# Second layer's attention to the context: four heads to a 128-row tile of 32-row slots, keys on the partitions

**Trace summary.** The page is one execution under the profiler, slowest core; times in us unless marked ns, Lnnn a source line. Parts: engine busy times, 40 slices in busy tenths (PEclk is TensorE's granted clock), DMA queues, the critical chain, the costliest instruction groups (busy, mean ns, idle before and its releaser), DMA issues. The chain is left out here.

```text
span 897.1 us, 15513 instructions; the slowest of 8 cores (885.7 to 897.1 us)
## 1 busy us (share of the span) xinstructions
PE 797.7 (89%) x5674; PEld 465.5 (52%) x5674; DVE 484.6 (54%) x942; ACT 430.1 (48%) x892; POOL 198.9 (22%) x394
## 2 busy tenths in 40 slices
PE   7998989999989999898799988999888898689875
PEld 5555643333344444444555566666565666456653
DVE  5566588888444688876677623124353215333421
ACT  1221258888855567763178861203436111660640
POOL 1003355665250001000487410020010001001000
PEclk9999999999985799999999989999999997779996
DMA  8300000000000000000001523030070405000000
GB/s 232 90 1 1 0 2 2 3 1 2 2 0 1 2 1 1 1 1 0 8 16 22 168 98 127 14 93 1 1 257 1 155 0 166 1 1 1 0 1 15
DMA packets 15369, 33.42 MB, mean 37 GB/s; under 512 B 7744, under 2 KB 11360, under 8 KB 14656
## 3 DMA queue, kind: packets, MB, share of 16 engines
q1 hardware_dynamic: 14720, 30.95, 11.0%
q10 hardware_dynamic: 576, 1.48, 0.6%
HBM read 31.02 MB, written 0.33 MB: 35 GB/s over the span
## 5 line engine op out<-in xcount | busy, mean ns | idle before, releaser
L1769 DVE TENSOR_REDUCE max_all<-units 128x4 f32<-128x1024 f32 (+1 forms) x120 | 144.1, 1202 | 35.2 <-PE units L1591 19.6
L1739 ACT ACTIVATE l0s_statistics_E<-units,scalars 128x512 f32<-128x512 f32 x160 | 105.5, 691 | 20.3 <-PE units L1614 19.3
L2083 ACT ACTIVATE l0s_apply_E<-units,scalars 128x1024 f32<-128x1024 f32 x80 | 88.0, 1117 | 31.7 <-PE units L1973 31.3
L2171 DVE TENSOR_SCALAR l0s_apply_E_int<-l0s_apply_E 128x1024 bf16<-128x1024 f32 x80 | 57.3, 716 | 38.6 <-ACT l0s_apply_E L2083 34.7
L1614 PE MATMUL units<-l0s_statistics_shifted,arena 32*128 32x256 bf16 x320 | 59.5, 271 | 9.0 <-ACT l0s_statistics_E L1739 8.9
L1200 PE MATMUL units<-l0s_wqkv_sb,project_turned 128*128 128x320 f32 x192 | 58.3, 447 | 1.4 <-DVE project_turned L1032 1.4
L1739 ACT ACTIVATE l0c_statistics_E<-units,scalars 120x512 f32<-120x512 f32 x80 | 51.9, 689 | 15.1 <-PE units L1611 14.9
L1627 PE MATMUL units<-l0s_statistics_E,l0s_statistics_ones 128*32 128x256 f32 x640 | 50.9, 391 | 0.7 <-ACT l0s_statistics_E L1739 0.4
L1200 PEld LDWEIGHTS units<-l0s_wqkv_sb,project_turned 128*128 128x128 f32 x192 | 35.2, 193 | 20.4 <-issue 7.6
L538 ACT ACTIVATE arena<-units,l_bias 128x104 f32<-128x104 f32 (+2 forms) x112 | 36.8, 384 | 14.4 <-DVE l_bias L595 14.4
L2001 PE MATMUL units<-l0s_apply_E_int,l0s_apply_V 128*32 128x256 bf16 x320 | 35.0, 303 | 6.8 <-DVE l0s_apply_oT L2115 3.5
(11 more groups left out here) (408 smaller groups left out, 1582.0 us busy)
## 6 DMA issues: line engine op xcount, KB each, us to landing
arena<-in_l0f_w SPq DMA_DIRECT2D x1, 3840.0 KB, 15.7
weights<-in_l1f_w SPq DMA_DIRECT2D x1, 3840.0 KB, 15.1
x_sb<-in_x SPq DMA_DIRECT2D x1, 1600.0 KB, 7.7
arena<-in_l0f_w SPq DMA_DIRECT2D x1, 1600.0 KB, 18.9
weights<-in_l1f_w SPq DMA_DIRECT2D x1, 1600.0 KB, 18.3
arena<-in_l_wo SPq DMA_DIRECT2D x1, 1600.0 KB, 8.6
l0s_wqkv_sb<-in_l0s_wqkv ACTq DMA_DIRECT2D x3, 480.0 KB, 7.2
ctx_blocks<-l0c_statistics_k_rows SPq DMA_DIRECT2D x28, 37.5 KB, 2.0
```

The lines of the kernel that those rows point to most:

```text
L1739: nc.scalar.activation(E[0:key_parts, m % E_UNITS, 0:cols], exp_bank(m)[0:key_parts, 0:cols], ACT.Exp, scale=S[0:key_parts, SCORE:SCORE + ...
L1769: nc.vector.tensor_reduce(G.max_all[:, i * HALVES:(i + 1) * HALVES, AT_ONCE * p:AT_ONCE * (p + 1)] .rearrange("p t h -> p h t"), scores_of ...
L2083: nc.scalar.activation(E[0:kk, n % BUFFERS], unit(n)[0:kk, :, 0:KT * N], ACT.Exp, scale=S[0:kk, SCORE:SCORE + 1]).then_inc(exp_ready.sem, 1)
L2171: nc.vector.tensor_scalar(E_int[0:kk, n % BUFFERS].rearrange("p a n -> p (a n)"), E[0:kk, n % BUFFERS].rearrange("p a n -> p (a n)"), MAGI ...
```

**Starting point.**

- time before, median of 3: 894.43 us (894.12 to 897.13)
- profiled execution, its own time: 898.91 us
- its span on the slowest core (core 3): 897.1 us
- spans of the eight cores: 885.7 to 897.1 us
- busy over the span: PE 797.7 us (89%), ACT 430.1 us (48%), DVE 484.6 us (54%), POOL 198.9 us (22%)
- stage `l1s`, first to last work: 593.8 to 648.7 us
- stage `l1c`: 648.9 to 697.7 us
- stage `l1f` begins: 698.0 us

**Reference program.**

```python
def _ln(x, g, b):
    m = jnp.mean(x, axis=-1, keepdims=True)
    v = jnp.mean(jnp.square(x - m), axis=-1, keepdims=True)
    return (x - m) * jax.lax.rsqrt(v + EPS) * g + b

def _attn(x, ctx, wq, wk, wv, wo, bo, heads):
    b, n, _ = x.shape                 # 8, 256, 320
    j = ctx.shape[1]                  # 120 here
    dh = wq.shape[1] // heads         # 16
    scale = dh ** (-0.5)
    q = (x @ wq).reshape(b, n, heads, dh).transpose(0, 2, 1, 3)
    k = (ctx @ wk).reshape(b, j, heads, dh).transpose(0, 2, 1, 3)
    v = (ctx @ wv).reshape(b, j, heads, dh).transpose(0, 2, 1, 3)
    sim = jnp.einsum('bhid,bhjd->bhij', q, k) * scale
    a = jax.nn.softmax(sim, axis=-1)
    out = jnp.einsum('bhij,bhjd->bhid', a, v)
    return out.transpose(0, 2, 1, 3).reshape(b, n, heads * dh) @ wo + bo

# second block
h1 = _ln(x, n1_g, n1_b)
x = _attn(h1, h1, q1, k1, v1, o1_w, o1_b, heads) + x          # "l1s"
h2 = _ln(x, n2_g, n2_b)
x = _attn(h2, context, q2, k2, v2, o2_w, o2_b, heads) + x     # "l1c": the change
h3 = _ln(x, n3_g, n3_b)
...                                                           # "l1f": feed forward
```

**Change tried.** The stage `l1c` is no longer built by `attention_phase` but by a new `context_slots_phase`. Each head has a slot of 32 rows, four heads to a tile, five tiles. Row 16 of a slot holds one in the keys; the negated maxima are written into column 16 of each slot of a padded tile, turned, and added to the queries, so that a second product of keys and queries gives the scores less their maximum with keys on the partitions. One exponential takes a tile of four heads, and one product with values and a column of ones gives sums and outputs. Keys and values are projected from the context straight from `ctxT`, ahead of the norm's transposes. The function has a second form (`two`) that this kernel does not call. `WARM_KEYS` is 8, `WARM_SLOTS` 16, `WARM_SLOTS_TURNED` 4.

```diff
+def context_slots_phase(nc, G, name, scale, segments):
...
+        KEYS_AT, PITCH = 4, 128
+        keys_place = lambda c0, c1: G.psum[:, KEYS_AT * 512:KEYS_AT * 512 + QT * PITCH] \
+            .rearrange("p (j n) -> p j n", n=PITCH)[:, :, c0:c1]
+        queries_at = [6, 7, 3, 2, 6]
+        query_place = lambda j: bank(queries_at[j], 0, N)
+        values_place = lambda s: bank(2 + s, 0, C)
+        largest_place = bank(7, 0, N)
+        sums_place = lambda s: bank(6, s * N, (s + 1) * N)
+        outs_place = lambda j: [bank(2 + j % 2, s * N, (s + 1) * N) for s in range(len(segments))]
+        rows_place = lambda k: bank([7, 0, 1][k], 0, N)
...
+            @block.gpsimd
+            def _(g):
+                if two:
+                    P.wait_loads(g)
+                nc.gpsimd.memset(S.V[:, :, :, :], 0.0).then_inc(S.values_zeroed, 1)
+                nc.gpsimd.memset(S.largest[:, :, :, :], 0.0).then_inc(S.zeroed, 1)
+                g.wait_ge(S.values_zeroed, 1)
+                if two:
+                    for s in range(2):
+                        last = nc.gpsimd.tensor_scalar(S.V[:, s, :, ROW], S.V[:, s, :, ROW], key_mask[:, s:s + 1],
+                                                       None, ALU.add)
+                    last.then_inc(S.values_zeroed, 1)
+                    g.wait_ge(x_in_psum, 2)
+                else:
+                    nc.gpsimd.memset(S.V[:, :, :, ROW:ROW + 1], 1.0).then_inc(S.values_zeroed, 1)
+                    norm.gpsimd(g, 0)
+                    g.wait_ge(*norm.xn_ready.at(0, HALVES))
+                S.gpsimd_bias(bo)
...
+                def keys():
+                    for j in range(QT):
+                        for w, (k0, k1) in zip(wk, segments):
+                            for k, ck in enumerate(XKS):
+                                last = nc.tensor.matmul(keys_place(k0, k1)[:, j], w[0:ck, k, j * 128:(j + 1) * 128],
+                                                        G.ctxT[0:ck, k, k0:k1], start=k == 0, stop=k == len(XKS) - 1,
+                                                        skip_group_check=True)
+                    last.then_inc(keys_projected, 1)
+                def values(s):
+                    for k, ck in enumerate(XKS):
+                        last = nc.tensor.matmul(values_place(s)[0:M], G.ctxT[0:ck, k, :], wv[s][0:ck, k, :],
+                                                start=k == 0, stop=k == len(XKS) - 1)
+                    last.then_inc(values_projected, 1)
+                def queries(*js):
+                    for j in js:
+                        for k in range(2):
+                            nc.tensor.matmul(query_place(j), wq[:, k, j * 128:(j + 1) * 128], x_turned[:, k, :],
+                                             start=k == 0, stop=False, skip_group_check=True)
+                    for n, j in enumerate(js):
+                        r = 0 if two else n * TAIL
+                        last = nc.tensor.matmul(query_place(j), wq[r:r + TAIL, 2, j * 128:(j + 1) * 128],
+                                                x_turned[r:r + TAIL, 2, :], start=False, stop=True,
+                                                tile_position=(r, 0), skip_group_check=True)
+                    last.then_inc(queries_projected, 1)
+                def scores(j, first):
+                    if first:
+                        pe.wait_ge(half_scored, j + 1)
+                    elif j:
+                        pe.wait_ge(S.max_ready, j)
+                        pe.wait_ge(queries_copied, j)
+                    for t in range(HALVES):
+                        for c in (first, first + 2):
+                            r, at = c * SLOT, c * N + t * PITCH
+                            last = nc.tensor.matmul(G.psum[:, at:at + M], S.qT[r:r + SLOT, j, t * 128:(t + 1) * 128],
+                                                    S.kT[r:r + SLOT, j, :], start=True, stop=True,
+                                                    tile_position=(r, 0), skip_group_check=True)
+                    last.then_inc(S.scores_ready if first else half_scored, 1)
+                def largest(j):
+                    pe.wait_ge(S.max_ready, j + 1)
+                    if j:
+                        pe.wait_ge(S.shifted, j)
+                    else:
+                        pe.wait_ge(queries_copied, 1)
+                    S.tensor_largest(pe, j, largest_place)
+                def shifted_scores(j, first):
+                    if first:
+                        pe.wait_ge(half_shifted, j + 1)
+                    else:
+                        pe.wait_ge(S.shifted, j + 1)
+                        if j:
+                            pe.wait_ge(S.exp_ready, j)
+                    for c in (first, first + 2):
+                        r, at = c * SLOT, KEYS_AT * 512 + c * N
+                        last = nc.tensor.matmul(G.psum[0:M, at:at + N], S.kT[r:r + SLOT, j, :],
+                                                S.shiftedT[r:r + SLOT, j, :], start=True, stop=True,
+                                                tile_position=(r, 0), skip_group_check=True)
+                    last.then_inc(S.turned_scores if first else half_shifted, 1)
+                def sums_and_outs(j):
+                    pe.wait_ge(S.exp_ready, j + 1)
+                    if j:
+                        pe.wait_ge(S.sums_read, j)
+                    else:
+                        pe.wait_ge(values_copied, 1)
+                        pe.wait_ge(S.values_zeroed, 2)
+                        pe.wait_ge(queries_copied, QT - 1)
+                    for s in range(len(segments)):
+                        for c in range(PER_TILE):
+                            r = c * SLOT
+                            last = nc.tensor.matmul(sums_place(s)[r:r + SLOT, :], S.V[0:M, s, j * PER_TILE + c, :],
+                                                    S.E[0:M, j % 2, c, :], start=True, stop=True,
+                                                    skip_group_check=True)
+                    last.then_inc(S.summed, 1)
+                def outs(j):
+                    if j >= 2:
+                        pe.wait_ge(S.normed, j - 1)
+                    S.tensor_outs(pe, j, outs_place(j))
+                P.warm_bank(pe, 0, WARM_SLOTS)
+                if two:
+                    x_transposes()
+                P.wait_loads(pe)
+                keys()
+                if two:
+                    pe.wait_ge(x_ready, 2)
+                else:
+                    values(0)
+                    P.warm_bank(pe, 0, WARM_KEYS)
+                    norm.transpose(pe, 0, (0, 1), bank(6)).then_inc(norm.turned_in_psum.sem, 1)
+                    norm.transpose(pe, 0, (2,), bank(7)).then_inc(norm.turned_in_psum.sem, 1)
+                    P.warm_bank(pe, 0, WARM_SLOTS_TURNED)
+                    pe.wait_ge(*norm.turned_ready.at(0, 2))
+                queries(0)
+                queries(1, 2)
+                pe.wait_ge(keys_copied, 1)
+                pe.wait_ge(first_queries_copied, 1)
+                scores(0, 0)
+                scores(0, 1)
+                if not two:
+                    pe.wait_ge(values_copied, 1)
+                queries(3, 4)
+                largest(0)
+                scores(1, 0)
+                if two:
+                    pe.wait_ge(queries_copied, 3)
+                    values(0)
+                scores(1, 1)
+                if two:
+                    values(1)
+                for j in range(QT):
+                    if j + 2 < QT:
+                        scores(j + 2, 0)
+                    shifted_scores(j, 0)
+                    if j + 2 < QT:
+                        scores(j + 2, 1)
+                    else:
+                        sums_and_outs(j - 1)
+                    shifted_scores(j, 1)
+                    if j + 1 < QT:
+                        largest(j + 1)
+                    if 1 <= j < QT - 2:
+                        sums_and_outs(j - 1)
+                    if j >= 2:
+                        outs(j - 2)
+                pe.wait_ge(S.normed, 2)
+                S.tensor_rows(pe, 0, rows_place(0))
+                outs(3)
+                sums_and_outs(4)
+                S.tensor_products(pe, wo, (0,))
+                outs(4)
+                pe.wait_ge(S.normed, 4)
+                S.tensor_rows(pe, 1, rows_place(1))
+                S.tensor_products(pe, wo, (1,))
+                pe.wait_ge(S.normed, 5)
+                S.tensor_rows(pe, 2, rows_place(2))
+                S.tensor_products(pe, wo, (2,))
...
+                nc.scalar.activation(scratch[:, :], G.ident[0:1, 0:1], ACT.Exp, scale=0.0)
+                P.wait_loads(act)
+                act.wait_ge(keys_projected, 1)
+                for s, (k0, k1) in enumerate(segments):
+                    last = nc.scalar.activation(S.kT[:, :, k0:k1], keys_place(k0, k1), ACT.Identity,
+                                                bias=slot_ones[:, s:s + 1])
```

(162 more changed lines are left out.)

**Estimate beforehand.** The prediction took the length of `l1c` to go straight into the kernel's end: up to 671, rounds 16 us to 687, tail 8.5, so 49.0 to about 46 us, 3 less, 891.4; predicted 891.3 us, range 886 to 896.5.

**After the run.** About level: a run takes 0.47% more time than it did.

| | before | after |
|---|---|---|
| median time | 895.60 us | 900.06 us |
| ratio after to before, 95% interval | | 1.0047 (1.0033 to 1.0062) |
| profiled execution, its own time | 898.91 us | 906.89 us |
| span of the slowest core | 897.1 us (core 3) | 904.7 us (core 6) |
| spans of the eight cores | 885.7 to 897.1 us | 886.7 to 904.7 us |

The kernel is 0.47% slower. Stage lengths are taken core by core, from the first work of a stage to the first of the next; only the end of `l2` is taken, in every kernel alike, some 1.5 us after the first work of `l3`. Executions in which one die ran at a lower clock than the other are left out of every ratio here; for one experiment this leaves too few for a ratio.

A forecast was written before the change was run, and what follows sets the result against it.

The forecast's parts named there:

- the rounds at full clock: Middle of `l1c`: five rounds of four heads, three of 4.0 us, two of 2.5 to 3; 16 us against 27.6.
- a core to gain from fewer dips: Middle part of `l1c`: fewer dips of the granted clock (0.94 before) may gain a core 1 to 2 us more.
- The way to slower that was named: Rounds of `l1c`: single bank of scores, 5.5 us a round if narrow products do not overlap; kernel 898 us; slower 0.10.
- The starting point: Length of the old `l1c`, the second layer's attention to the context: 49.0 us (648.9 to 698.0).
- Work given back at the front: Ahead of the norm's transposes: warm products 3.85 and 1.9 us, keys 2.5, values 1.25; transposes near 658.6 instead of 653.3.
- the stage's length goes straight into the end: All eight cores run `l1c` alone, nothing else pending, so its 3 us less come off the kernel's end.

**Why the prediction was wrong.**

The forecast was 891.3 us, in a range of 886 to 896.5, for a stage three microseconds shorter. Measured were 900.06 us against 895.60, ratio 1.0047 (1.0033 to 1.0062). The main cause is TensorE's clock: in the rebuilt stage the granted clock is at half, 1.2 GHz, for 27 to 34 us on every core, against none or 3.4 us in the old one. The stage took 56.3 to 59.4 us, where the old one took 47.4 to 49.0. With 15 products added that do nothing but fill TensorE's idle time ahead of the rounds and in them, the clock stayed full on seven cores, the stage took 47.1 us there, and the kernel 0.9985 of before (0.9971 to 0.9999) instead of 1.0047.

- **The failed step: the rounds at full clock.** The forecast summed five rounds, one for each four heads, three of 4.0 us and two of 2.5 to 3, from durations at full clock, and put the loss to a lower clock at nothing; it even expected a core to gain from fewer dips. At full clock the length of a round was right: with the idle time filled it took 3.87 us. (The sum was not: three of 4.0 and two of 2.5 to 3 make 17 to 18 us, where the forecast went on with 16. The filled kernel took 17.2.) As the change stood a round took 5.55 us, because scores, shifted scores and the turn of the maxima stand in one loop with VectorE's maximum, and these products ran at half speed. What made the clock fall is shown in part. On the fastest core TensorE waited 1.3 us for the maxima right ahead of the rounds, and 1.4 us after that wait the clock fell; waits of 1.6 and 0.6 us followed, all between groups of narrow products (32 rows by 120 columns). More work in these waits held the clock. But the old stage waited too: on a core whose clock stayed full through it, TensorE waited up to 1.2 us at a time and was busy for only 2.35 us of one stretch of 4, against 2.67 of the 4 us ahead of the fall in the new stage. So the narrow products may have a part in it; no run separates them from the idle time. The Trainium skill, "TensorE: Matmul & The Clock Gate", section "A second HAM failure mode: psum-queue depth-cycling", tells of a kernel in which frequent short idles between groups of products, while it cycles through PSUM banks, make the clock swing between its two levels. This case's traces agree in so far as the clock fell with no idle above 1.3 us in the 20 us ahead of it, with one difference: it did not swing in the rounds but stayed low through 27.4 us.
- **The way to slower that was named.** It had a round of 5.5 us, for the reason that narrow products do not overlap, and 898 us. The length of a round came true (5.55 us), the reason did not: at full clock the 24 instructions of scores and shifted scores took 1.9 us, near the 1.7 that was assumed with overlap, and the same 24 took 3.3 us at half clock. The 898 us were near the 900.06 by luck, since that way had the stage at 52 us and not at 56 to 59, and knew nothing of what came back later in the kernel.
- **The starting point.** The old stage was put at 49.0 us, from the slowest core. That core had a short low stretch in it (mean clock 0.97); the others took 47.4 to 48.0 us. With the clock held, the new stage takes 47.1 us (22.2 to the rounds, 17.2 in them, 7.7 behind), where 46 was forecast (22, 16, 8.5). So of the forecast gain of 3 us only 0.3 us were there even at full clock: 1.6 us lay in the starting point and about 1.1 in the new stage, above all in the sum of the rounds.
- **Work given back at the front: right in kind, 1.2 us too dear.** TensorE does keys, values and 24 warm products (products whose results nobody reads) ahead of the norm's transposes and comes to the first query product 10.9 us after the stage's start (12.1 was forecast; in the old stage the first projection of all came after 5.3). With the transposes put first and twelve warm products left out, the stage was 3.1 us shorter, and the clock fell all the same for 27.4 us.
- **That the stage's length goes straight into the end: wrong.** The stage became 7 to 12 us longer, core by core, the kernel 4.5 us. The attention of the third layer, with not one instruction changed, became about 7 to 9 us shorter on six cores (68.9 to 69.2 us instead of 75.7 to 77.7) and 3 to 5 us on two. It is not spared by the low stretch ahead: a core that had none in the changed stage had 68.4 us, and with 1.5 us of warm products put between the two stages, the rebuilt stage as it was, it took 75.9 to 77.7 us on all cores and the kernel 904.3 us (ratio 1.0103, 1.0074 to 1.0131). So a small shift of the moment at which the attention starts can decide whether its clock falls after 7 to 9 us or only after 23. Not every shift does: with ten more warm products in the old stage, which made it 3.3 us longer, the attention stayed at 74.7 to 77.9 us. So most of what the stage lost was given back by luck of timing on six cores, about half of it in the kernel's time, which is that of its slowest core; the 0.47% understates what the rebuilt stage costs.

Not settled are what fixes the moment of the fall in that attention, whether idle time or narrow products make the clock fall in the rounds, whether less than 15 filling products would hold it, and what the filling and the shorter front give together.

**What to carry to other kernels.**

A rebuild that shortens the chain of an engine off TensorE can still lose, if TensorE's clock falls in its new loop of waits and narrow products: put the granted clock of the stretch into the sum, not only the durations, and price the loop at half clock as the way to slower. When a stage further on changes its length without a change in its code, look at its granted clock core by core before explaining it; move it by one or two microseconds and see if it flips. Take the length of a stage from several cores, since the slowest one may hold a dip that the others lack.

**What the runs showed of the hardware.**

- 15 products more (30 instructions, at most 1.5 us of work in a gap) made a stage 9.2 us shorter, 47.1 instead of 56.3 us, by holding TensorE's clock at full.
- Once low, the clock stayed at half for 27.4 us although TensorE was busy 24.64 us of them; it came back in the tail of the stage. The stage before had a stretch with TensorE busy 2.35 of 4.00 us, and kept full clock.
- On 32 rows, 24 matmul instructions of float32 (16 of 120 columns, 8 of 256) took 1.9 us at full clock and 3.3 us at half.
- The same attention stage takes 68.2 to 69.2 us or 72.7 to 77.9 us, by the time after its start at which the clock first falls (22.6 to 23.5 us, or 6.9 to 8.2 us); four cores lay between, 71.2 or 71.3 us with the fall after 8.7 or 8.8 us. With 1.5 us of warm products ahead of it all eight cores took the long form in one kernel (six had the short one without them), and in another five of eight took the short form (two without them); the slowest core hid the latter in the time (0.9984 against 0.9985).
